# Moving the bias of V to the rows of x, c2's parts to POOL, and the turns of the first attention tile

## What was changed

The matmul that added `fc_b` to each V tile is gone, with the parts and the row of ones that it used. In its place `fc_b` is loaded as 128 equal rows, and POOL adds them to the rows of `x` (two tiles at a time, after each of the first eight `leaky`); VectorE waits for that before it adds the attention to the rows. POOL's loop over `leaky` is written out. The parts of c2 (`c2_wide`, `c2_hi`, `c2_lo`) are made by POOL, ahead of fc's parts, and no longer by VectorE. Two turns of the first attention tile come after eight V tiles and the other two after all sixteen (before: three after twelve V tiles, one after all), the later V tiles go through three banks, and the work of ScalarE and VectorE between the V tiles is ordered anew.

```diff
@@ value_bank
-            return bank[t % 5] if t < T - 4 else bank[3 + t % 2]
+            return bank[t % 5] if t < T // 2 else bank[(3, 4, 2)[(t - T // 2) % 3]]
@@ sync
-            sp.wait_ge(bias_zero, 1)
-            sp.dma_start(fcb_raw[0:1, :], fc_b.unsqueeze(0)).then_inc(small_in, 16)
-            sp.dma_start(fcb_raw[32:33, :], fc_b.unsqueeze(0)).then_inc(small_in, 16)
+            sp.dma_start(fcb_rows[:, :], fc_b.unsqueeze(0).to_broadcast([P, D])).then_inc(small_in, 16)
@@ gpsimd
-            pool.tensor_copy(ones_r[:, :], ones[0:FCK, :]).then_inc(one_rows, 1)
-            pool.wait_ge(small_in, 16 * SMALL)
-            pool.wait_ge(one_rows, 1)
-            pool.tensor_copy(fcb_parts[:, :], fcb_raw[:, :]).then_inc(bias_hi, 1)
-            pool.wait_ge(bias_hi, 1)
-            pool.tensor_tensor(fcb_parts[32:FCK, :], fcb_raw[32:FCK, :], fcb_parts[32:FCK, :].bitcast(F32),
-                               ALU.subtract).then_inc(bias_ready, 1)
-            pool.wait_ge(bias_ready, 1)
             pool.wait_ge(proj_step, 2 * DB)
+            for b in range(DB):
+                pool.tensor_scalar(c2_wide[:, b, :], ones[:, :], c2_cols[:, b:b + 1], SLOPE, ALU.mult, ALU.mult)\
+                    .then_inc(c_ready, 1)
+            pool.wait_ge(c_ready, DB)
+            pool.tensor_copy(c2_hi[:, :, :], c2_wide[:, :, :]).then_inc(c2_rounded, 1)
+            pool.wait_ge(c2_rounded, 1)
+            pool.tensor_tensor(c2_lo[:, :, :], c2_wide[:, :, :], c2_hi[:, :, :].bitcast(F32), ALU.subtract)\
+                .then_inc(c2_ready, 1)
...
-            leaky(0, 0)
-            leaky(1, 1)
-            with pool.Fori(1, T // 2) as k:
-                for par in range(2):
-                    leaky(2 * k + par, par)
+            def bias_rows(g):
+
+                ts = slice(2 * g, 2 * g + 2)
+                if g == 0:
+                    pool.wait_ge(xn_even, T // 2)
+                    pool.wait_ge(xn_odd, T // 2)
+                    pool.wait_ge(small_in, 16 * SMALL)
+                pool.tensor_tensor(x_sb[:, ts, :], x_sb[:, ts, :],
+                                   fcb_rows[:, :].unsqueeze(1).to_broadcast([P, 2, D]), ALU.add).then_inc(x_biased, 1)
+
+            for t in range(T):
+                leaky(t, t % 2)
+                if t < T // 2:
+                    bias_rows(t)
@@ scalar
             relu(0, 0, 0)
+            round_value(2)
             relu_row(0, 0)
-            for t in range(2, 4):
-                round_value(t)
             relu(0, 0, 1)
-            for t in range(4, 8):
+            for t in range(3, 6):
                 round_value(t)
             exponent(0, 0, 0)
+            for t in range(6, 8):
+                round_value(t)
+            exponent(0, 0, 1)
             act.wait_ge(s1_ready, 2)
             relu(1, 1, 0)
+            round_turned(0, 0)
+            round_value(8)
             relu_row(1, 1)
-            for t in range(8, 10):
-                round_value(t)
-            exponent(0, 0, 1)
-            for t in range(10, 12):
-                round_value(t)
+            round_turned(0, 1)
+            round_value(9)
             relu(1, 1, 1)
-            round_value(12)
-            round_turned(0, 0)
-            round_value(13)
-            round_turned(0, 1)
-            for t in range(14, T):
+            for t in range(10, T):
                 round_value(t)
@@ vector
-            vec.wait_ge(proj_step, 2 * DB)
             vec.wait_ge(consts, CONSTS)
-            for b in range(DB):
-                vec.tensor_scalar(c2_wide[:, b, :], ones[:, :], c2_cols[:, b:b + 1], SLOPE, ALU.mult, ALU.mult)\
-                    .then_inc(c_ready, 1)
-            vec.wait_ge(c_ready, DB)
-            vec.tensor_copy(c2_hi[:, :, :], c2_wide[:, :, :]).then_inc(c2_rounded, 1)
-            vec.wait_ge(c2_rounded, 1)
-            vec.tensor_tensor(c2_lo[:, :, :], c2_wide[:, :, :], c2_hi[:, :, :].bitcast(F32), ALU.subtract)\
-                .then_inc(c2_ready, 1)
...
+                vec.wait_ge(x_biased, t // 2 + 1)
                 vec.scalar_tensor_tensor(x_sb[:, bass.ds(t, 1), :], attn_bank[par][:, 0:D].unsqueeze(1),
...
+            masked(0)
+            spread_s2(0, 0)
+            rest_value(0)
+            vec.wait_ge(s2_tail_ready, 1)
+            spread_tail(0, 0)
+            for t in range(1, 4):
+                rest_value(t)
+            masked(1)
+            spread_s2(1, 1)
+            for t in range(4, 6):
+                rest_value(t)
+            spread_tail(1, 1)
+            for t in range(6, 8):
+                rest_value(t)
+            mask(2, 0, 1)
+            rest_turned(0, 0)
+            rest_value(8)
+            rest_turned(0, 1)
+            for t in range(9, 11):
+                rest_value(t)
+            masked(2)
+            spread_s2(2, 0)
+            for t in range(11, 13):
+                rest_value(t)
+            spread_tail(2, 0)
+            for t in range(13, T):
+                rest_value(t)
             after(vec.tensor_reduce(same_expert[:, :], ident[:, :].rearrange("p (t e) -> p e t", e=E), AXIS, ALU.add))
...
@@ tensor
-                    pe.wait_ge(v_ready, t - 4 if t < T - 4 else t - 3 if t < T - 2 else t - 1)
+                    pe.wait_ge(v_ready, t - 4 if t < T // 2 + 2 else t - 2)
...
-                pe.matmul(value_bank(t)[:, 0:D], ones_r[:, :], fcb_parts[:, :], start=False, stop=True)\
-                    .then_inc(v_psum, 1)
+                mm.then_inc(v_psum, 1)
...
-                    pe.wait_ge(v_ready, T - 4)
+                    pe.wait_ge(v_ready, T - 2 if q == 2 else T // 2 - 2 + q)
...
-            for t in range(T - 4):
+            for t in range(T // 2):
                 value(t)
-            for q in range(TURNS):
+            for q in range(2):
                 turn(0, 0, q)
-            for t in range(T - 4, T):
+            for t in range(T // 2, T):
                 value(t)
-            for q in range(TURNS, QUADS):
+            for q in range(2, QUADS):
                 turn(0, 0, q)
```

More of the change, by code:

```diff
@@ L54, in graph_attention_experts @@
     B2K = 32 + E
-    FCK = 33
     DX = D + 2
@@ L159, in graph_attention_experts @@
         c2_lo = spare("c2_lo", [P, DB, P], F32R)
-        fcb_raw = spare("fcb_raw", [FCK, D])
-        fcb_parts = spare("fcb_parts", [FCK, D], F32R)
-        ones_r = spare("ones_r", [FCK, P], F32R)
         gnn_ws = spare("gnn_ws", [P, 2 * DB, D], F32, 1)
@@ L166, in graph_attention_experts @@
         b2_rows = at("b2_rows", Z + 3 * K, [B2K, D])
+        fcb_rows = at("fcb_rows", Z + 5 * K, [P, D])
         b1_raw = at("b1_raw", Z + 2 * K, [E * FB, P])
@@ L262, in graph_attention_experts @@
         s2_psum = sem("s2_psum"); s2_tail_ready = sem("s2_tail_ready")
-        bias_zero = sem("bias_zero"); bias_hi = sem("bias_hi"); bias_ready = sem("bias_ready")
+        x_biased = sem("x_biased")
         v_psum = sem("v_psum"); v_hi_ready = sem("v_hi_ready"); v_ready = sem("v_ready")
@@ L280, in graph_attention_experts @@
         b2_selected = sem("b2_selected")
-        tables = sem("tables"); experts_known = sem("experts_known"); one_rows = sem("one_rows")
+        tables = sem("tables"); experts_known = sem("experts_known");
         pool_passed = sem("pool_passed")
@@ L298, in graph_attention_experts @@
         XG = 4
-        SMALL = 6
+        SMALL = 5
         LATE = 5
@@ L373, in _ @@
             pool.memset(ones[:, :], 1.0).then_inc(pool_step, 1)
-            pool.memset(fcb_raw[:, :], 0.0).then_inc(bias_zero, 1)
             pool.memset(fc_ext[:, :, D + 1:DX], 0.0).then_inc(consts, 1)
@@ L924, in _ @@
                 mask(t, t, 0)
+            vec.wait_ge(s2_psum, QUADS - 1)
+            masked(0)
[25 more added lines that the diff above has]
+                rest_value(t)
             after(vec.tensor_reduce(same_expert[:, :], ident[:, :].rearrange("p (t e) -> p e t", e=E), AXIS, ALU.add))
@@ L927, in _ @@
                                     same_expert[:, :].unsqueeze(1).to_broadcast([P, T, E]), ALU.mult))
[L929 to L951, removed]
             for t in range(0, 2):
@@ L1230, in value @@
                 for n, (left, right, b) in enumerate(passes):
-                    pe.matmul(value_bank(t)[:, 0:DX], left[:, b, t * P:(t + 1) * P], right[:, b, :],
-                              start=(n == 0), stop=False)
-                pe.matmul(value_bank(t)[:, 0:D], ones_r[:, :], fcb_parts[:, :], start=False, stop=True)\
-                    .then_inc(v_psum, 1)
+                    mm = pe.matmul(value_bank(t)[:, 0:DX], left[:, b, t * P:(t + 1) * P], right[:, b, :],
+                                   start=(n == 0), stop=(n == len(passes) - 1))
+                mm.then_inc(v_psum, 1)
             def turn(t, par, q):
@@ L1269, in _ @@
             pe.wait_ge(fc_ready, 1)
-            pe.wait_ge(one_rows, 1)
-            pe.wait_ge(bias_ready, 1)
-            for t in range(T - 4):
+            for t in range(T // 2):
                 value(t)
```

(6 more changed lines are left out.)

## The computation

```python
x = x + gnn(layernorm(x), adj, W, a_w, a_b, fc_w, fc_b)   # x: 2048 x 256, adj: 2048 x 2048
x = x + experts(layernorm(x), ...)                          # 8 experts, top 2, FF 1024

def gnn(h, adj, W, a_w, a_b, fc_w, fc_b):
    s1 = (h @ W[:256]) @ a_w
    s2 = (h @ W[256:]) @ a_w
    e = s1[:, None] + s2[None, :] + a_b
    e = where(e >= 0, e, 0.2 * e)
    e = where(adj > 0, e, -9e15)
    return softmax(e, axis=1) @ (h @ fc_w + fc_b)
```

## Where the time went without the edit

| | |
|---|---|
| median of 3 runs | 486.46 us (486.18 to 487.42) |
| the profiled execution | 486.56 us, span 484.7 us |
| busy: TensorE (PE) / VectorE (DVE) / ScalarE (ACT) / POOL | 457.8 / 369.7 / 319.0 / 245.8 us |
| PE idle before the last three transposes of xn | 3.35 us, waiting for DVE's xn_t_lo |
| first s2 product / first product of V / first product of attention | 24.60 / 31.06 / 55.69 us |
| POOL's leaky sum of 128x1024, mean | 2410 ns, 32 of them |
| mean granted clock of TensorE | 0.981 of full speed |

### One profiled run, no edit

One profiled execution on the slowest core, in us unless ns is written; L12 is line 12 of the kernel. 1 busy time (PEld: TensorE's weight loads), 2 busy tenths in 40 slices (PEclk: granted clock), 3 DMA queues, 4 the chain that ended last, 5 costly groups with the idle time before them and its releaser, 6 DMA issues.

```text
span 484.7 us, 10749 instructions
## 1 busy us (share of the span) xinstructions
PE 457.8 (94%) x3633; PEld 436.0 (90%) x3633; DVE 369.7 (76%) x676; ACT 319.0 (66%) x547; POOL 245.8 (51%) x232
## 2 busy tenths in 40 slices
PE   7599999999999999987999999999999999999992
PEld 7587899999999977877899999999999999999981
DVE  5979699999998564963987787777777887557670
ACT  1736699988888653013666666666666666779980
POOL 2316289878777100564255555555555544457412
PEclk9999999999999999998999999999999999999996
DMA  7414336546475059922022222122222121221100
GB/s 254 176 75 186 130 131 260 204 193 257 183 257 171 2 168 327 348 90 66 24 34 53 46 32 43 35 41 36 43 41 43 34 32 33 34 39 33 19 3 2
DMA packets 28407, 50.61 MB, mean 104 GB/s; under 512 B 3618, under 2 KB 23028, under 8 KB 26324
## 3 DMA queue, kind: packets, MB, share of 16 engines
q1 hardware_dynamic: 20884, 40.83, 23.5%
q0 software_dynamic: 7488, 9.32, 10.6%
HBM read 41.74 MB, written 9.31 MB: 105 GB/s over the span
## 4 chain that ended last, share of the span: by engine, by line
PE 50%; DMA 1%; DVE 1%; issue 1%; ACT 0%; POOLq 0%; POOL 0%; DVEq 0%; ACTq 0%
PE bank L1410 23%; PE s_rows L1372 14%; PE bank L1372 4%; PE s_rows L1389 4%; PE bank L1355 2%; PE bank L1415 2%; PE bank L1389 1%; DMA out<-y_sb,add_now 1%; DMA x_rows<-xn_dram,gather_now 1%; POOLq L67 0%; DVE h_lo L1130 0%; DVE w_lo L1105 0%; DVE w_lo L1085 0%; DVE h_hi L1128 0%; ACT w_hi L521 0%
## 5 line engine op out<-in xcount | busy, mean ns | idle before, releaser
L486 POOL DMA_INDIRECT out<-y_sb,add_now x39 | 73.8, 1891 | 104.3 <-ACT y_sb L725 81.4
L429 POOL TENSOR_TENSOR z<-z,relu_part 128x1024 f32<-128x1024 f32 x32 | 77.1, 2410 | 41.2 <-ACT relu_part L548 41.2
L521 ACT ACTIVATE w_hi<-w_sb 128x1024 fp32r x76 | 78.0, 1056 | 14.5 <-PE bank L1372 12.1
L1410 PE MATMUL bank<-w_hi,h_hi 128*128 128x256 f32 x304 | 86.6, 285 | 0.9 <-DVE w_lo L1105 0.9
L1410 PE MATMUL bank<-w_lo,h_hi 128*128 128x256 f32 x304 | 86.0, 283 | 0.0
L1410 PE MATMUL bank<-w_hi,h_lo 128*128 128x256 f32 x304 | 85.9, 283 | 0.0
L1258 PE MATMUL bank<-v_hi,pt_hi 128*128 128x258 f32 x256 | 77.5, 303 | 0.5 <-DVE v_lo L920 0.5
L1258 PE MATMUL bank<-v_hi,pt_lo 128*128 128x258 f32 x256 | 72.5, 283 | 0.0
L1258 PE MATMUL bank<-v_lo,pt_hi 128*128 128x256 f32 x256 | 71.7, 280 | 0.0
L1105 DVE TENSOR_TENSOR w_lo<-w_sb,w_hi 128x1024 fp32r<-128x1024 f32 x44 | 51.9, 1222 | 22.7 <-ACT w_hi L521 22.6
L715 ACT ACTIVATE h_full<-s_rows,b_cols 128x256 f32<-128x256 f32 (+1 forms) x140 | 52.6, 441 | 20.3 <-DVE h_lo L1130 18.4
(11 more groups left out here) (219 smaller groups left out, 1141.5 us busy)
## 6 DMA issues: line engine op xcount, KB each, us to landing
adj_sb<-adj SPq DMA_DIRECT2D x16, 1024.0 KB, 4.8
w_sb<-L_ffn_W SPq DMA_DIRECT2D x16, 512.0 KB, 5.6
w_sb<-L_ffn_W SPq DMA_DIRECT2D x8, 1024.0 KB, 11.9
x_sb<-x SPq DMA_DIRECT2D x4, 512.0 KB, 5.4
out<-x_sb SPq DMA_DIRECT2D x4, 512.0 KB, 7.6
xn_dram<-xn SPq DMA_DIRECT2D x4, 512.0 KB, 5.3
x_rows<-xn_dram,gather_now POOLq DMA_INDIRECT x39, 2.9
out<-y_sb,add_now POOLq DMA_INDIRECT x39, 3.8
```

Of the source, the lines that this page charges most:

```text
L429: pool.tensor_tensor(z[:, par, cols], z[:, par, cols], relu_part[:, cols], ALU.add)\
L486: pool.indirect_dma_start(out=out, out_offset=bass.IndirectOffsetOnAxis(ap=add_now[:, par, h:h + 1], axis=0), in_=y_sb[:, par, h, :], in_o ...
L521: return act.activation(dst, src, ACT.Copy)
L1410: mm = pe.matmul(y[:, 0:D], left[:, fb, rows], right[:, fb, :], start=(fb == 0 and right is hi and left is h_hi), stop=False)
```

## Timing with the edit

New time over old: 0.9887, so faster.

The changed kernel takes 480.82 us (median of 4 runs, 479.68 to 481.33) against 486.32 us of the kernel before beside it: ratio 0.9887, 95% interval 0.9862 to 0.9912, so it is faster by 0.9 to 1.4%. The profiled execution took 480.71 us, with a span of 479.0 us and a mean granted clock of 0.986.

What follows compares the result with a forecast made beforehand. Three waits set the pace in turn: VectorE's c2 and low parts, TensorE's V tiles, then attention on TensorE throughout. 486.46 - 2.5 - 4.0, with nothing added in attention, gives about 480.0 us; range 477.3 to 482.8 us.

Steps and rivals of the forecast that it cites:

- The two first terms: Before attention: c2's move to POOL, 2.5 us gained, and V tiles without the bias matmul, 4 us gained.
- the third: In attention: TensorE sets the pace end to end, POOL's additions just fit, so nothing is added to the time.
- c2 on POOL: Before V's products: VectorE starts xn's low parts earlier, transposes and s2 products come about 2.77 us earlier; counted as 2.5 us.
- The V stage: TensorE's sixteen V tiles: without the bias matmul 6.4 to 8 us less, capped at 5.2 us by VectorE; counted as 4 us.
- the cap: In the V stage: VectorE is busy for 12.01 of 15 us and its work stays, which limits the gain to 5.2 us.
- Attention: In each attention tile: POOL has 1.4 us free, an addition takes about 1.2 us, so nothing is added.
- The way to a slower kernel: Additions meet VectorE's port use, eight tiles stretch 1 us each, first-stage waits drop TensorE's clock: about 488 us; slower, chance 0.05.
- the rival: The slower case: port collisions in eight attention tiles plus a lower TensorE clock from first-stage waits, about 488 us; chance 0.05.

## Review

### Why the prediction was right in its sum, and where its steps failed

The forecast was 480.0 us, between 477.3 and 482.8; the kernel takes 480.82 us. The main cause of the gain is that attention begins 8.58 us earlier (55.69 to 47.11 us): 3.96 us from the stages up to the first product of V, where c2 no longer holds up VectorE, and 4.62 us from the V stage, by the new order above all. 2.09 us are given back in attention, where POOL, with the additions, needs 7.86 us a tile and TensorE 7.49. The two first terms were set too low (by 1.46 and 0.62 us) and the third, of 2.09 us, was missed. These errors cancel almost to nothing, so that the forecast came so close is luck.

- *c2 on POOL: 2.5 us.* The mechanism was right: the transposes and s2 products move forward because VectorE starts the low parts earlier, and POOL's c2, estimated at 2 us, took 2.0. The term was mis-sized: 3.96 us. Counted from the end of the first layer norm's statistics, which takes out when x arrived, the first product of V comes 4.18 us earlier (17.08 to 12.90 us). With c2 put back on VectorE alone it comes after 14.96 us, so 2.06 us are c2's by that run, and 2.12 us are left. Of these, 0.65 us are VectorE's eight rows of xn (3.32 us before, 2.67 after), beside which POOL no longer splits fc_b; with that split put back they took 3.08 us. The other 1.47 us are TensorE's own pace: twelve transposes and the wait behind them took 1.61 instead of 2.28 us and the 24 s2 products 5.66 instead of 6.46. The granted clock of the 7 us around these products was 0.83 before, after an idle time of 3.35 us, and 1.00 after one of 0.66 us. The prediction counted the wait, and not the slow clock behind it. Whether these 1.47 us belong to c2's move as well stays open: with c2 back on VectorE the wait was only 1.29 us, because TensorE had made the transposes before it at a clock of 0.58, and no slow stretch followed.
- *The V stage: 4 us, from a tile that is 0.4 to 0.5 us shorter on TensorE, capped by VectorE, whose work stays; the order mostly serves this chain.* The size was nearly right (4.62 us), but the step that shares it out failed. With the bias matmul put back and the new order kept, the stage took 21.58 us at a clock of 1.00, without one wait of TensorE: order and c2's place alone give 3.05 us. In the kernel before, TensorE waited 1.15 us for VectorE before the first turns, made twelve transposes in 2.45 us at half speed (a granted clock of 0.50), and waited 0.47 us more before attention. With the old order kept and the matmul gone, additions on POOL, the stage took 24.65 us, as much as before. In the new order the matmul is worth 21.58 - 20.01 = 1.57 us (up to 2.47 by the spread of this stage over executions), of the 6.4 to 8 us of TensorE time that the prediction gave it, since TensorE then waits for VectorE four times, 3.78 us in all. Nor does VectorE's work stay, on which the cap rests: it was busy for 19.36 us of the stage before and 17.12 us after, and for 21.49 us with the old order and no bias matmul. About 2 us of the first difference are its `spread_tail` (the last 512 columns of the masked scores of a row tile), three of which took 4.62 us before, two of them mostly under POOL's sums, and 2.61 us after.
- *Attention: POOL has 1.4 us free in each tile, the addition takes 1.2, "it just fits, so nothing is added".* This step failed. The addition did take 1.28 us, but the gap was not free. VectorE's `spread_tail`, with both tensor operands in SBUF, ran in it for 0.73 us. With the addition there it lasts 1.69 us, and the sum that follows on POOL 2.87 instead of 2.40 us. POOL's turn comes to 7.86 us, above TensorE's 7.49, for six tiles in a row: 6 x 0.37 = 2.2 us, and attention measured 2.09 us longer. Without that stretch of 0.46 us the turn would be 7.40 us, an estimate from the same rows, and would have fitted. Without the additions attention took 118.63 us, as before the change (118.64). With the same additions after every second sum it took 118.89 us, and the kernel 478.19 us.
- *The way to a slower kernel: additions run into VectorE's port use, 1 us a tile, and waits of the first stage drop TensorE's clock.* The collision came, and between these two engines; its price was 0.37 us a tile in six tiles. The clock did not fall with it: it rose from 0.83 to 1.00 around the s2 products, and the V stage had 0.91 after 0.93. The prediction gave this half of the rival no price of its own.

The Trainium skill says in "SBUF — State Buffer", section "SBUF: two separate sides", that VectorE and GpSimd have a port pair in common that is "an exclusive lock, not a bandwidth split". By that section a VectorE instruction takes it in a two-port mode, or when it has two SBUF inputs, and then only against a GpSimd instruction that reads SBUF. The trace agrees for both forms of the masked scores: `spread_tail` (two SBUF inputs) goes from 0.73 to 1.69 us and ends 0.6 us after the addition does, and `spread_s2` (the first 1536 columns), with one input in PSUM, keeps 1.74 us. The mask, with one SBUF input, stretches too, from 1.21 to 2.80 us under a POOL sum; no run shows in which mode it ran.

Two things stay open beside the 1.47 us above. The matmul's removal and POOL's additions were not told apart under the old order: that run had both, so the 24.65 us may hide a gain from the one and a loss from the other. And the trade as a whole, the seventh product for the additions in the new order, has no sure sign: by the stages it is worth 1.57 - 2.09 = -0.5 us, by the medians of the whole kernel +0.87 us (481.69 us with the matmul and no additions, 480.82 us with the change), and both lie within the spread from run to run. With the matmul kept, c2's move and the order alone brought the kernel to 0.989 of its time before, the same as the whole change. With the additions spread over all tiles the median is 2.6 us lower and attention 1.84 us shorter.

### What to carry to other kernels

An idle gap of an engine is not room by itself: look at what the other engines do in just that gap, and above all what VectorE does with two SBUF operands in a gap of POOL. Work that must go to an engine near its limit is better spread over all turns of a loop than packed into the first ones, because a long turn and a short one evened out here, and six long ones did not. And when a stage is a chain over three engines, first order it so that the busiest never waits, and only then make its work shorter.

### What the runs showed of the hardware that was not expected

- A VectorE instruction with two SBUF operands that meets a POOL addition ends only 0.6 us after it, and then holds the POOL instruction behind it by 0.46 us: 0.73 to 1.69 us, and 2.40 to 2.87. In the V stage with the old order and no bias matmul, `spread_tail` stretched to 2.63 us and the mask (128x2048) from 1.21 to 2.80 us under POOL's sums. It works the other way too: a POOL instruction on one column takes 1.21 us when it starts just behind the mask, and 0.19 us elsewhere, so POOL's busy time holds waiting.
- Idle time of TensorE can cost more than itself. With the old order and no bias matmul TensorE waited 3.46 and 2.62 us, the granted clock of an 8.8 us stretch was 0.58, and V products stood 0.21 us apart instead of 0.12; with the new order and the bias matmul it did not wait in 21.58 us, and the clock was 1.00. Not every wait does it: with c2 back on VectorE TensorE waited 1.29 us, and the 7.27 us from there to the first product of V had 1.00.
- Tiles that finish every 7.02 us on VectorE are not TensorE at a faster pace. In the kernel before VectorE trails TensorE at the first tile and catches up at 7.02 us a tile until it meets TensorE's 7.49; TensorE's turns stand 1.87 us apart, four to a tile, all along.
